# Moving the first two experts' weighted sums, the residual and the output sums from VectorE to ScalarE, GpSimd and TensorE in a four-stage transformer kernel

**Trace summary.** How to read it: one execution, slowest core, us unless ns; L and a number is a source line. 1 busy time by engine, 2 the same in 40 slices (tenths; PEclk the granted TensorE clock), 3 DMA queues, 4 the chain that set the end, 5 groups by cost and what they waited for, 6 DMA issues and landing times.

```text
span 416.7 us, 9881 instructions
## 1 busy us (share of the span) xinstructions
PE 308.5 (74%) x3074; PEld 273.3 (66%) x3074; DVE 334.9 (80%) x1022; ACT 238.3 (57%) x639; POOL 283.4 (68%) x436
## 2 busy tenths in 40 slices
PE   0422368878998799888988698789769896995642
PEld 0311258767897678777976596679659795994621
DVE  1469788589979998999899889997597878887444
ACT  2535135336745785678567656686345945965634
POOL 3367979688997979697979966967577763341010
PEclk9999999999999999989999999999896999997565
DMA  5946401220230114011211130004200000010000
GB/s 150 281 140 197 119 13 40 77 66 14 69 111 14 57 39 123 23 38 57 91 40 58 52 108 2 21 14 115 59 14 2 25 15 2 0 40 1 2 13 13
DMA packets 34451, 24.14 MB, mean 58 GB/s; under 512 B 3616, under 2 KB 32096, under 8 KB 34400
## 3 DMA queue, kind: packets, MB, share of 16 engines
q1 hardware_dynamic: 33680, 23.32, 18.9%
q10 hardware_dynamic: 720, 0.20, 0.2%
HBM read 16.16 MB, written 7.34 MB: 56 GB/s over the span
## 4 chain that ended last, share of the span: by engine, by line
PE 40%; DVE 21%; POOL 13%; issue 11%; ACT 7%; DMA 4%; SPq 2%; DVEq 0%; POOLq 0%; ACTq 0%
PE ps_d L1360 9%; PE ps_z L1126 6%; POOL tree L904 5%; PE ps_z L1128 4%; PE ps_z L1127 4%; DVE shifted L1501 4%; POOL attn L910 3%; DVE head_max L1495 3%; PE ps_a L1134 2%; DVE m_u L1534 2%; DVE y L1569 2%; PE ps_sc L1151 2%; DMA wo_t<-in_wo 1%; DMA k_rows<-rows_dram 1%; DMA q_rows<-rows_dram 1%
## 5 line engine op out<-in xcount | busy, mean ns | idle before, releaser
L1126 PE MATMUL ps_z<-m_xhi,w_hi 128*128 128x256 f32 x240 | 79.1, 330 | 13.1 <-DVE m_h L1542 7.3
L1360 PE MATMUL ps_d<-wdn,m_h 128*128 128x128 f32 x512 | 70.7, 281 | 9.4 <-DVE y L1569 5.8
L910 POOL TENSOR_TENSOR attn<-attn,head_inv 128x1024 f32<-128x1024 f32 x32 | 75.7, 2369 | 0.0
L995 ACT ACTIVATE m_tanh<-ps_z 128x256 f32<-128x256 f32 x120 | 45.7, 383 | 48.1 <-PE ps_z L1128 48.0
L1360 PEld LDWEIGHTS ps_d<-wdn,m_h 128*128 128x128 f32 x512 | 62.8, 193 | 13.5 <-issue 6.7
L1127 PE MATMUL ps_z<-m_xhi,w_lo 128*128 128x256 f32 x240 | 70.5, 294 | 0.0
L1128 PE MATMUL ps_z<-m_xlo,w_hi 128*128 128x256 f32 x240 | 70.2, 293 | 0.0
L1126 PEld LDWEIGHTS ps_z<-m_xhi,w_hi 128*128 128x128 f32 x240 | 48.4, 201 | 19.8 <-DVE m_u L1534 7.9
L1534 DVE SCALAR_TENSOR_TENSOR m_u<-m_tanh,ps_z 128x256 f32<-128x256 f32 x120 | 49.4, 412 | 12.2 <-ACT m_tanh L995 9.5
L855 POOL TENSOR_TENSOR m_h<-m_u,m_z 128x256 f32<-128x256 f32 x56 | 41.1, 735 | 25.1 <-DVE m_u L1534 25.0
L904 POOL TENSOR_TENSOR tree<-tree 128x256 f32<-128x256 f32 (+2 forms) x90 | 46.4, 516 | 7.1
(11 more groups left out here) (299 smaller groups left out, 799.3 us busy)
## 6 DMA issues: line engine op xcount, KB each, us to landing
rows_dram<-qk_parts SPq DMA_DIRECT2D x16, 192.0 KB, 2.1
k_rows<-rows_dram SPq DMA_DIRECT2D x16, 192.0 KB
q_rows<-rows_dram SPq DMA_DIRECT2D x16, 192.0 KB
w_raw<-in_w SPq DMA_DIRECT2D x2, 1024.0 KB, 8.8
rows_dram<-qk_parts SPq DMA_DIRECT2D x16, 128.0 KB, 1.8
x_in<-in_x SPq DMA_DIRECT2D x8, 128.0 KB, 2.5
ct_in<-in_ctx_t SPq DMA_DIRECT2D x8, 128.0 KB, 2.5
rows_dram<-qk_parts SPq DMA_DIRECT2D x16, 64.0 KB, 1.6
```

Of the source, the lines that this page charges most:

```text
L910: pool.tensor_tensor(e, e, head_inv[:, u % 2].unsqueeze(1).to_broadcast([P, HEADS, HALF]), ALU.mult).then_inc(s_attn, 1)
L995: act.activation(m_tanh[:, k % 2], tile_bank(p, k)[:, 0:TOK], ACT.Tanh, scale=0.5).then_inc(s_mt, 1)
L1126: pe.matmul(dst, hi_w, hi_x, start=start, stop=False)
L1360: last = pe.matmul(ps_d[:, b * P:(b + 1) * P], m_h[:, m % 4, b * P:(b + 1) * P], wdn[:, m], start=(k == 0), stop=(k == TPE - 1))
```

**Timings so far.**

- measured time, median of 3 (range): 420.04 us (419.83 to 422.73)
- the profiled execution's own time; its span: 418.53 us; 416.7 us
- PE busy, share of the span, instructions: 308.5 us, 74%, 3074
- DVE: 334.9 us, 80%, 1022
- ACT: 238.3 us, 57%, 639
- POOL: 283.4 us, 68%, 436
- mean granted TensorE clock: 0.944
- chain of waits that ended last, by engine: PE 40%, DVE 21%, POOL 13%, issue 11%, ACT 7%, DMA 4%

**Task.**

```python
x = x + jnp.tanh(g_xattn[0]) * _L0_xattn_ref(ctx_1024, ctx_1024, _layernorm(x), ...)   # attention, 16 heads, softmax over heads
x = x + jnp.tanh(g_ffn[0]) * _L0_ffn_ref(_layernorm(x), ...)                           # 8 experts
x = x + jnp.tanh(g_xattn[1]) * _L1_xattn_ref(_layernorm(x), ctx_1024, ...)             # bidirectional attention
x = x + jnp.tanh(g_ffn[1]) * _L1_ffn_ref(_layernorm(x), ...)                           # quantized gated FFN

def _L0_ffn_ref(x, gate_kernel, w0_kernel, w1_kernel, wo_kernel):
    gate_logits = jnp.einsum('ble,en->bln', x, gate_kernel)
    top_k_weights, top_k_indices = jax.lax.top_k(gate_logits, TOP_K)
    softmax_probs = jax.nn.softmax(top_k_weights.astype(jnp.float32), axis=-1)
    weights = jnp.zeros_like(gate_logits)
    weights = weights.at[b_idx, l_idx, top_k_indices].set(softmax_probs)
    layer_w0 = jnp.einsum('ble,neh->blnh', x, w0_kernel)
    layer_w1 = jnp.einsum('ble,neh->blnh', x, w1_kernel)
    layer_mult = jax.nn.silu(layer_w0) * layer_w1
    intermediate = jnp.einsum('blnh,nhe->blne', layer_mult, wo_kernel)
    return jnp.einsum('blne,bln->ble', intermediate, weights)

def _act_quant(x):
    scale = 127.0 / jnp.clip(jnp.max(jnp.abs(x), axis=-1, keepdims=True), 1e-05)
    xq = jnp.clip(jnp.round(x * scale), -128.0, 127.0) / scale
    return x + jax.lax.stop_gradient(xq - x)

def _bitlinear(x, w):
    return jnp.einsum('bsi,oi->bso', _act_quant(x), _weight_quant(w))
gate = jax.nn.silu(_bitlinear(x, w_gate))
up = _bitlinear(x, w_up)
return _bitlinear(gate * up, w_down)
```

**Patch.**

- `y`: for the first two experts ScalarE multiplies the result in `ps_d` by the token's weight into a new `y_raw`, and GpSimd adds it to `x1` or `y`; VectorE does the other six experts.
- `x1`: PE adds the residual, by a matmul of the identity with `x_res` into the same bank, with the output weights and bias scaled by the gain once at the start; ScalarE copies the sum to `x1`.
- `out`: in all pairs but the last, ScalarE scales `batch_bank` into a new `o_raw` and GpSimd adds `x3` for both batches at once. The last pair keeps VectorE's step.
- The factor 1/127 goes into the clamp, which takes away one multiplication by 127 in each of the two chains of scales; the two other multiplications go to ScalarE.
- `x3` has two buffers, used in turn.
- Every number of `WHEN` is new, so each engine's order changes, and the order of `y`, `x1` and `out` with it. Only some of these entries are shown.

```diff
@@ -30,6 +30,8 @@
 POOL_TILES = (1, 3, 5, 7, 9, 11, 13)
 DVE_TILES = tuple(k for k in range(TILES) if k not in POOL_TILES)
+POOL_SUMS = 2
+DVE_SUMS = EXPERTS - POOL_SUMS
 INNER = 512
 NI = INNER // P
 EPS = 1e-5
...
-    "pool.y_res": (9892, 13416, 18166, 21999, 26351, 30594, 34149, 37516),
...
+    "pool.y_res": (10146, 13497, 18680, 21748, 25871, 30185, 34967, 36907),
...
+    "pool.out": (16179, 20417, 24828, 28696, 32836, 36263, 38294, 0),
+    "pool.y": (
+        (7457, 11079, 14842, 19265, 23130, 27386, 31609, 35054),
+        (7538, 11221, 15370, 19488, 23506, 27979, 32140, 35261),
+    ),
...
+    "act.x1": (
+        (4701, 7674, 11904, 15530, 19381, 23774, 28814, 32382),
+        (5114, 8583, 12327, 16496, 20587, 24891, 29234, 33157),
+    ),
+    "act.o_raw": (
+        (15440, 19581, 23585, 27714, 31961, 35226, 37828, 0),
+        (16133, 19822, 24304, 28646, 32786, 36024, 38185, 0),
+    ),
+    "act.y": (
+        (7096, 10661, 14721, 18932, 23029, 27268, 31538, 34678),
+        (7218, 10883, 14994, 19108, 23286, 27768, 31837, 35066),
+    ),
...
@@ -583,7 +599,7 @@
         f_q2c = sb("f_q2c", [P, 2])
         f_w4 = sb("f_w4", [P, 2, P])
         y_res = sb("y_res", [P, 2, P])
-        x3 = sb("x3", [P, 2, P])
+        x3s = sb("x3", [P, 2, 2, P])
         g_st = sb("g_st", [P, 2, 6])
...
@@ -871,15 +890,29 @@
                     pool.tensor_tensor(tprob[:, :, 0:1], th_half[:].unsqueeze(1).to_broadcast([P, 2, 1]), tsum[:],
                                        ALU.mult).then_inc(s_tp, 1)
                     pool.tensor_tensor(tprob[:, :, 1:2], texp[:], tsum[:], ALU.mult).then_inc(s_tp, 1)
+                for n in range(POOL_SUMS):
+                    if p := due(now, "pool.y", n):
+
+                        pool.wait_ge(s_yr, p.count(2 * POOL_SUMS, 2 * n + 2))
+                        if n:
+                            pool.wait_ge(s_yp, p.count(POOL_SUMS, n))
+                        else:
+                            wait(pool, s_fyb, p.before().count(1, 1))
+                            wait(pool, s_fc, p.before().count(2, 2))
+                        pool.tensor_tensor(y[:], y_raw[:, n], (y if n else x1)[:], ALU.add).then_inc(s_yp, 1)
                 if p := due(now, "pool.f_rstd"):
                     rstd(p, s_fmv, s_frs, f_mv, f_rs)
                 if p := due(now, "pool.y_res"):
                     wait(pool, s_x3, p.before().count(1, 1))
-                    pool.wait_ge(s_y, p.count(2 * EXPERTS, 2 * EXPERTS))
+                    pool.wait_ge(s_y, p.count(2 * DVE_SUMS, 2 * DVE_SUMS))
                     pool.wait_ge(c_thbo, 1)
                     pool.tensor_tensor(y_res[:], y[:], bl_all[:].unsqueeze(1).to_broadcast([P, 2, P]),
                                        ALU.add).then_inc(s_fyb, 1)
+                if (p := due(now, "pool.out")) and p.after():
+                    pool.wait_ge(s_os, p.count(2, 2))
+                    wait(pool, stored, p.before().count(16, 16))
+                    pool.tensor_tensor(o_sb[:], o_raw[:], x3(p), ALU.add).then_inc(s_o, 2)
                 if p := due(now, "pool.g_rstd"):
                     rstd(p, s_gmv, s_grs, g_mv, g_rs)
                 if p := due(now, "pool.f_prod"):
...
@@ -937,6 +970,9 @@
                 if due(now, "act.th"):
                     act.wait_ge(w_out, 80)
                     act.activation(th[:], gains[:], ACT.Tanh).then_inc(c_th, 1)
+                if due(now, "act.wo_scale"):
+                    act.wait_ge(c_th, 1)
+                    act.activation(wo_s[:], wo_t[:], ACT.Identity, scale=th[:, 0:1]).then_inc(c_wo, 1)
                 if p := due(now, "act.ct_hi"):
                     act.wait_ge(ld_c, p.count(16, 16))
                     wait(act, s_v, p.before(2).count(1, 1))
...
@@ -1011,6 +1047,11 @@
                         act.wait_ge(s_pv, p.count(2, b + 1))
                         wait(act, s_res, p.before().count(2, b + 1))
                         act.activation(o_t[:, b], ps_a[:, 0:P], ACT.Copy).then_inc(s_ot, 1)
+                for b in range(2):
+                    if p := due(now, "act.x1", b):
+                        act.wait_ge(s_res, p.count(2, b + 1))
+                        wait(act, s_yp, p.before().count(POOL_SUMS, 1))
+                        act.activation(x1[:, b], ps_a[:, 0:P], ACT.Copy).then_inc(s_x1, 1)
                 if p := due(now, "act.v_diag"):
                     if p.first:
...
@@ -1021,6 +1062,15 @@
                         dst = v_diag[:, b].rearrange("p g (m s) -> p g m s", s=VSTEP)[:, :, :, 0:DH]
                         src = value_bank(p)[:, b * P:(b + 1) * P].rearrange("p (g m d) -> p g m d", g=HEADS // 4, d=DH)
                         act.activation(dst, src, ACT.Copy).then_inc(s_vd, 1)
+                for n in range(POOL_SUMS):
+                    if p := due(now, "act.y", n):
+
+                        act.wait_ge(s_dn, p.count(EXPERTS, n + 1))
+                        act.wait_ge(s_w, p.count(1, 1))
+                        wait(act, s_yp, p.before().count(POOL_SUMS, n + 1))
+                        for b in range(2):
+                            act.activation(y_raw[:, n, b], ps_d[:, b * P:(b + 1) * P], ACT.Identity,
+                                           scale=weights[:, b, n:n + 1]).then_inc(s_yr, 1)
                 if p := due(now, "act.top_exp"):
                     act.wait_ge(s_tdf, p.count(1, 1))
                     wait(act, s_tp, p.before().count(5, 5))
...
@@ -1085,11 +1135,14 @@
                             act.activation(f_w4[:, b], wl[:, 3], ACT.Identity,
                                            scale=f_q2c[:, b:b + 1]).then_inc(s_fw, 1)
                 if p := due(now, "act.g_r"):
-                    act.wait_ge(s_gsc, p.count(5, 5))
+                    act.wait_ge(s_gsc, p.count(3, 3))
                     wait(act, s_gq, p.before().count(1, 1))
                     for b in range(2):
                         act.activation(g_r[:, b], g_h[:, b], ACT.Identity, scale=g_sc[:, b, 0:1],
                                        bias=round_col[:, 0:1]).then_inc(s_gr, 1)
+                    if p.first:
+                        act.wait_ge(c_wm, 5)
+                    act.activation(g_sc[:, :, 1], g_amc[:], ACT.Identity, scale=cg[:, 0:1]).then_inc(s_gsz, 1)
                 if p := due(now, "act.g_qt"):
                     wait(act, s_gu, p.before().count(4, 4))
                     for g in groups(p):
...
@@ -1099,20 +1152,27 @@
                 for u in range(4):
                     if p := due(now, "act.g_tanh", u):
                         act.wait_ge(s_gu, p.count(4, u + 1))
+                        act.wait_ge(s_gsz, p.count(1, 1))
                         wait(act, s_guu, p.count(4, u - 1))
                         act.activation(g_tanh[:, u % 2], unit_bank(p, u)[:, 0:256], ACT.Tanh,
                                        scale=g_sc[:, u // 2, 1:2]).then_inc(s_gt, 1)
                 for b in range(2):
                     if p := due(now, "act.g_pr", b):
-                        act.wait_ge(s_gps, p.count(8, 4 * b + 4))
+                        act.wait_ge(s_gps, p.count(4, 2 * b + 2))
                         wait(act, s_gpq, p.before().count(2, b + 1))
                         act.activation(g_pr[:, b], g_p[:, b], ACT.Identity, scale=g_ps[:, b, 0:1],
                                        bias=round_col[:, 0:1]).then_inc(s_gpr, 1)
+                        act.activation(g_ps[:, b, 1:2], g_pmc[:, b:b + 1], ACT.Identity, scale=cg[:, 2:3]).then_inc(s_gpo, 1)
                     if p := due(now, "act.g_pq", b):
                         act.wait_ge(s_gpr, p.count(2, b + 1))
                         wait(act, s_gpt, p.before().count(2, 2))
                         act.activation(g_pq[:, b], g_pr[:, b], ACT.Copy, bias=-ROUND).then_inc(s_gpq, 1)
+                    if (p := due(now, "act.o_raw", b)) and p.after():
+                        act.wait_ge(s_gd, p.count(2, b + 1))
+                        wait(act, s_o, p.before().count(2, 2))
+                        act.activation(o_raw[:, b], batch_bank(p, b)[:, 0:P], ACT.Identity,
+                                       scale=g_ps[:, b, 1:2]).then_inc(s_os, 1)
                     if p := due(now, "act.g_pt", b):
                         act.wait_ge(s_gpt, p.count(2, b + 1))
                         wait(act, s_gd, p.before().count(2, 2))
...
@@ -1338,9 +1398,11 @@
                         weighted(b, range(2, 4)).then_inc(s_pv, 1)
                     if p := due(now, "pe.out", b):
                         pe.wait_ge(s_ot, p.count(2, b + 1))
+                        pe.wait_ge(ld_res, p.count(16, 16))
                         if p.first:
-                            pe.wait_ge(w_out, 80)
-                        pe.matmul(ps_a[:, 0:P], o_t[:, b], wo_t[:], start=True, stop=False)
+                            pe.wait_ge(c_wo, 1)
+                        pe.matmul(ps_a[:, 0:P], ident[:], x_res[:, b], start=True, stop=False)
```

(160 more changed lines are left out.)

184 lines of the change are left out of this document (81 added, 103 removed), and 270 rows, old and new, of the table WHEN.

**After the run.** Change in run time: -3.3%.

The kernel after takes 406.7 us against 420.1 us before; the ratio is 0.9665, with a 95% interval of 0.9622 to 0.9708. The forecast was 411.5 us, in a range of 404 to 419 us. The profiled execution spans 404.5 us, 12.2 us less than before.

The account below looks back on a forecast made before the run. VectorE was taken to set the pace from 80 to 280 us, then GpSimd: 5 us gained there, some 8 over the kernel, about 1 in the last pair's chain; 420 less 8 to 9 gave 411.5 us, range 404 to 419.

Parts of the forecast that it names:

- The direction: From 80 to 280 us VectorE sets the pace, busy 182.93 of 200 us; faster by over 1% had chance 0.76.
- the fullest engine as a cap: From 80 to 280 us GpSimd takes over as fullest engine; pace-setting load falls only from 183 to 178 us, not by 16.
- what leaves VectorE: Weighted sums 10.9 us, residual steps 5.5, output sums 4.8, scale steps 5.6 and about 3: together 30 of VectorE's 335 us.
- The other terms: Work coming in: GpSimd gets 23 sums for y and the output, 17 us; PE gets 16 residual matmuls, near 5 us.
- ScalarE's 29 us: ScalarE gets 62 passes of 128x128 and 24 tiny ones, at most some 29 us, which its idle time holds.
- start and end: Both bound by latencies; only the last pair's chain, losing small scale steps, was given a gain, about 1 us.
- what was forecast for them: Last pair's chain loses two small scale steps, 154 and 195 ns per batch, and the like in g_sc: about 1 us.
- The slower end: GpSimd's in-order sums and longer handoffs for every pair, freed VectorE time idle: about 425 us; slower by over 1%, chance 0.08.

**Why the prediction came out in its range, and where its steps missed.**

**The direction held, and its cause in the main.** The forecast said that VectorE sets the pace and that taking work from it makes the kernel faster. With all moved work put back on VectorE, in the new orders, the kernel took 420.6 us; with the moves it took 406.7. VectorE's busy time fell by 22.4 us between these two (336.9 to 314.5), and the time by 14.7 us by the ratios: 0.65 us for each us. Work added to VectorE in the kernel after, 16.6 us that nothing waits for, cost 10.8 us, also 0.65 us for each us, with some 3 us of uncertainty. That is the main cause of the outcome: the four moves off VectorE, worth 14.7 us in the new orders. Put back one at a time, the experts' sums, the residual, the output sums and the scale steps cost 4.0, 3.8, 3.4 and 4.4 us, 15.6 together. That the moves act through VectorE's load alone is argued from the two equal prices and not shown: the first of them counts the 14.4 us that the moves put on GpSimd as free, and in the old orders the same moves brought no gain.

**The step that failed: the fullest engine as a cap.** The forecast took the fullest engine's busy time as what sets the pace; from VectorE's 183 of 200 us to GpSimd's 178 that allowed only 5 us in this stretch and 8 over the kernel, of the 16 freed there. (The step from 5 to 8 us wasn't worked out either; it counts gains outside the stretch, where the forecast said that latencies set the pace.) GpSimd did become the fullest engine there, with 178.94 of 200 us. But the stretch is not the kernel: over the 271.5 us from the first pair's end of the experts to the last's, PE is busy 239.69 us, VectorE 229.66 and GpSimd 219.06. And GpSimd is no hard cap: work added to VectorE, busy 173.87 of the same 200 us, cost 0.65 us for each us, and work added to GpSimd 0.6 (16.8 us more busy, 10.0 us slower). A reading that fits, though only argued: with all engines busy 70 to 90% and handing over to each other in fixed orders, the chain that sets the time passes through several of them, and a us on any of these lengthens it. In the new orders the moves took 13.5 us from the middle part (285.0 to 271.5 us from the first pair's end of the experts to the last's), not 8.

**The term that was mis-sized: what leaves VectorE.** Durations of the removed instructions were added up to 30 us; VectorE's busy time fell by 20.4. The removed durations were right (the busy times of VectorE's groups sum to 387 us before and to 358 after), but the instructions of an engine overlap: VectorE as a whole is busy 334.9 us before. Two of the experts' sums of 340 ns, one behind the other, take 0.60 us. The Trainium skill says in Perfetto Trace Analysis, Optimizing Scalar/DVE Operations, of an instruction's fixed overhead that its profiled latency is about twice its engine-busy time, since the half for the write acknowledgement overlaps with the next instruction; the trace agrees that there is an overlap, with 387 us in groups for 334.9 us busy, and doesn't show what it consists of. The other terms fit better: GpSimd 16.3 us where 17 were forecast, PE 3.2 where near 5. ScalarE's 29 us, again from durations, were 18.1 in busy time.

**The step that missed: start and end.** The forecast gave nothing to the start and 1 us to the end, as bound by latencies. They gave 3.3 and 2.6 us, nearly half of the 12.2 us between the profiled runs, and that is the new orders' part: with the old work and the new orders the start was 3.8 and the end 1.8 us shorter than before. Before, VectorE idled 5.3 us at the bias until `wo_t` had been loaded, with the low parts of the projection weights behind it, and ScalarE made the first normalized input only behind the projection of these. In the new order it makes it first, and PE transposes the first input at 11.26 us instead of 14.80. At the end, the scale steps give what was forecast for them, or less: the last part is 0.8 us shorter with the moves than without, and 0.6 us longer (34.3 instead of 33.7 us) with the scale steps alone put back.

**The middle is a sum of two.** The forecast said nothing of what the new orders do there. Alone, they made it 7.2 us longer (277.8 to 285.0 us), so that against the kernel before only 6.3 of the 13.5 us remain. So it is partly luck that the measured gain of 13.4 us lies as near to the forecast 8.5 as it does: the moves gave more than forecast, the ends gave what was not forecast, and the new orders took part of both back in the middle.

**The slower end.** It was to come from GpSimd's queue and longer handoffs, at 425 us; its terms, 0.5 us for each of 8 pairs and half of 17 us, add up to 12.5 us and so to some 432 us. In the new orders it did not come; but with the moves in the old orders, placed by a simple rule, the kernel took 433.1 us, with VectorE busy 18 us less than before. There the start was 3 us, the middle 12 us and the end 1 us longer. Neither the moves with this placing nor the new orders alone (420.6 us) gained anything; together they gained 13.4 us.

**What stays open.** Added work on GpSimd cost 0.6 us for each us, yet the 14.4 us that the change gives to it (from 285.3 us with the old work) seem to cost little. A part of the answer is that the work added to GpSimd also made VectorE 6.8 us busier, with no instruction more. If these 6.8 us are priced like the load added to VectorE, at 0.65, an estimate leaves 5.6 us for GpSimd's 16.8, or 0.33 us for each us. With this price the experts' sums and the output sums put back should cost 3.4 and 3.2 us (measured 4.0 and 3.4), but all four moves 9.8 us, against the 14.7 measured, so something is still missing from it. The sums may stand where GpSimd was idle, while the added load stood in front of its expert products; this wasn't tried. Nor was it tested whether any small disturbance of these orders costs some us, whatever the load. PE's clock is not the main cause: the kernel after took 407.1 us at a mean granted clock of 0.933 and 405.8 at 0.961, and the old work in the new orders 421.6 us at 0.931.

**What to carry to other kernels.**

When an engine is busy 90% of the time and the others 65 to 85%, moving work off it can pay by a price for each us that is found by adding idle work to it (here some 0.65), and the next fullest engine need not be a hard cap. Look in such a test whether another engine's instructions got longer too. Count what leaves in busy time, not in summed durations. Price the new order apart from the moved work: here it gave 5.6 us at the ends, took 7.2 in the middle, and with the old order, kept by a simple rule, the moves lost 3%.

**What the runs showed of the hardware.**

Products on VectorE with both inputs and the output in SBUF took 359 to 1933 ns for the same 128x256, with a mean of 608, while a product of the same shape with one input from PSUM took 410. The group by its tile (shortest, median and longest), and the longest one in the timeline of that kernel:

```profile
L1599 DVE TENSOR_TENSOR pad<-w_raw x40: 359/420/1933, 66.9 to 384.0; 128x256 f32<-128x256 f32 x40
```

```profile
166.30 2.37 POOL L944 TENSOR_TENSOR attn<-attn,head_inv 128x1024 f32<-128x1024 f32 x1
167.01 1.93 DVE L1599 TENSOR_TENSOR pad<-w_raw 128x256 f32<-128x256 f32 x1
```

It starts inside a GpSimd product and ends 0.27 us after it (168.94 against 168.67 us), as if it had waited for it. The Trainium skill says in SBUF — State Buffer, SBUF: two separate sides, that a VectorE operation with two SBUF inputs and a GpSimd operation that reads SBUF take turns on a port pair, for a whole instruction each; the 1933 ns agree. VectorE's small multiplications that build the experts' weights rose from 332 and 339 ns to 511 and 492 ns with three more SBUF products for each pair on GpSimd; the longest of them started at 277.07 us, at the same time as a GpSimd addition of 1.27 us, and took 1.31 us. The moved sums read PSUM on VectorE before the change, at 340 to 345 ns, so their gain doesn't come from this.
